# Row copies for the last scatters, an earlier split of the down bias, pad rows from two queues, and moved small operations of a Mamba and expert kernel

### Which function is being tuned?

```python
x = L0_attn_x                                   # (16, 512, 128) f32
x = x + layernorm(mamba(layernorm(x), ...))      # d_inner 256, 16 states, conv of 4 taps
x = x + layernorm(moe(layernorm(x), ...))        # 16 experts, top 4, MXFP4 weights
# mamba: h = dA * h + delta * B * u per state (a scan over 512 steps); y = sum_n C_n h_n + D u;
#        y * silu(res) @ out_w + residual
# moe:   logits -> top_k(4) -> softmax; gate, up (MXFP4 weights), GLU,
#        down projection + down bias, weighted sum over the four experts
```

### What was edited?

It has four parts.

- The unpacking of the expert weights moves from the set-up phase into the Mamba phase, under the preparation of batch 0. PE and ACT take the twelve transposes and stores in its slots 6, 8, 10 and 12. The codes use `hs` and `hc` as scratch.
- The scatters of batches 14 and 15 use copies of the rows, made by ACT in free buffers, one for each of the rounds 1 to 3 (the rows themselves serve round 0), so that no round waits for the one before. In the other batches two of the four scatters of a round stand in its first slot and none in its fourth.
- The down bias is split into its three bf16 parts in set-up, through DRAM into a tile of its own. The pad rows are written by SyncE's and ACT's queues, eight experts each.
- Of the scan stage's small operations two go from DVE to GpSimd (`pre_norm`, `post_xn`), one from DVE to ACT (`dl`, now a bias of four exponentials), `pos` goes to PSUM, `hp` and `slf` come ahead of the drive in slot 15, and `post_y` comes behind it in slot 2.

```diff
+WIDE = JT * ROW
+last_rows = {NB - 2: [spare[:, 0:WIDE], spare[:, WIDE:2 * WIDE], du[:, 0]...[:, 0:WIDE]],
+             NB - 1: [hc[:]...[:, k * WIDE:(k + 1) * WIDE] for k in range(TOPK - 1)]}
+UNPACKED = {6: (0, 1), 8: (2, 3), 10: (4, 5), 12: range(6, CHUNKS)}
...
 # SyncE
 load_x(0, xa[:], "xa_in")
 load_x(0, xb[:, 0], "xb_in")
+(loads of codes, scales and gate and up bias, from set-up)
+sp.dma_start(b3_d..., keep["bs3"][:]).then_inc(S["b3_out"], 16)
...
-with sp.Fori(0, NE) as e:
-    end = sp.value_load(endi[0:1, bass.ds(e, 1)], ...)
+for e in range(0, NE, 2):
+    end = sp.value_load(endi[0:1, e:e + 1], ...)
     sp.dma_start(rows_d[bass.ds(end, TILE), :]..., pad.bitcast(U32)).then_inc(S["padded"], 16)
...
 # ScalarE
 def post_exp(b):
-    act.wait_ge(S["d_ready"], b + 1)
-    nc.scalar.activation(ex[:], dl[:], ACT.Exp).then_inc(S["ex_ready"], 1)
+    act.wait_ge(S["top_ready"], b + 1)
+    nc.scalar.activation(nmax[:], top[:, :, 0], ACT.Copy, scale=-1.0).then_inc(S["nm_ready"], 1)
+    act.wait_ge(S["nm_ready"], b + 1)
+    for j in range(JT):
+        last = nc.scalar.activation(ex[:, j], top[:, j, 0:TOPK], ACT.Exp, bias=nmax[:, j:j + 1])
+    last.then_inc(S["ex_ready"], 1)
...
+def copy_rows(b):
+    act.wait_ge(S["rows_ready"], b + 1)
+    for dst in last_rows[b]:
+        nc.scalar.activation(dst...[:, :, 0:3 * DM], rows[:, b % 2, :, 0:3 * DM], ACT.Copy
+                             ).then_inc(S["copied"], 1)
+copy_rows(NB - 2)
+act.wait_ge(S["hc_ready"], NB * NS)
+nc.scalar.activation(keep["hs_wd"][:], keep["w_all"][:, 8 * CW:], ACT.Copy)
 for slot in range(NS):
     post(NB - 1, 1, slot)
-(the same copy into hs_wd; split of the down bias)
+copy_rows(NB - 1)
+for e in range(1, NE, 2):
+    (pad rows of expert e, by act.dma_start)
...
 # GpSimd
+def pre_shift(b, p):      # mr1 = -(mean * rr1), two operations, in slot 11
+def post_shift(b):        # m3 = -(mean * rr3), two operations, in slot 8
+def scatter_wide(b, p):
+    for i, k in enumerate((1, 2, 3, 0)):
+        pool.wait_ge(S["copied"], (TOPK - 1) * (b - NB + 2) + min(i + 1, TOPK - 1))
+        words = last_rows[b][k - 1]... if k else rows...[:, p]
+        nc.gpsimd.tensor_scalar(words[:, :, ID], idb[:], k, None, ALU.add)...
+        nc.gpsimd.tensor_copy(words[:, :, WEIGHT].bitcast(F32), wts[:, p, :, k])...
+        for j in range(JT):
+            nc.gpsimd.indirect_dma_start(rows_d, ..., words[:, j, :], None
+                                         ).then_inc(S["sc_last"], 16)
 def batch(b, p):
     for n in range(NS):
         scaled_state(b, n)
         if not early(b, 2):
-            scatter(b - 2, p, n // JT, n % JT)
+            k, j = n // JT, n % JT
+            if j == 0:
+                scatter(b - 2, p, k, 0)
+                scatter(b - 2, p, k, 1)
+            elif j < JT - 1:
+                scatter(b - 2, p, k, j + 1)
...
-for b in range(NB - 2, NB):
-    for i in range(JT * TOPK):
-        scatter(b, b % 2, i // JT, i % JT)
+for b in (NB - 2, NB - 1):
+    scatter_wide(b, b % 2)
...
 # VectorE
-def pre_norm(b, p): ...      # slot 14
-def post_xn(b): ...          # slot 9
 def post_hot(b):
-    nc.vector.tensor_tensor(dl[:], top[:, :, 0:TOPK], top[:, :, 0:1].to_broadcast(...),
-                            ALU.subtract).then_inc(S["d_ready"], 1)
 def post_sum(b):
+    pos = pQ[:, 2 * JT * NE:3 * JT * NE]...
     ...
+    nc.vector.tensor_tensor(hp[:], hot[:], pos..., ALU.mult).then_inc(S["rk_done"], 1)
+    nc.vector.tensor_reduce(slf[:], hp[:]..., AX.X, ALU.add).then_inc(S["post"], 1)
 def light(b, p, n):
-    if n == 2: post_y(b - 1, 1 - p)
 def heavy(b, p, n):
+    if n == 2: post_y(b - 1, 1 - p)
+unpack()                     # after pre_stats(0, 0)
+dve.wait_ge(S["stored"], CHUNKS)
 drive(0, 0, 0)
-(end of the phase: split of the down bias, five operations of 96 or 32 partitions x 2048)
...
 # TensorE, batch 0's preparation
 for slot in range(NS):
     first_of(-1, 1, slot, True, False)
     second_of(-1, 1, slot, True, False)
+    for c in UNPACKED.get(slot, ()):
+        turn_weights(c)
```

More of the change, by code:

```diff
@@ L92, in sem @@
             return ctx.enter_context(nc.semaphore(name))
[L94 to L101, removed]
-        ow_sum, ow_done = sb("ow_sum", [P, HALF]), sem("ow_done")
[L103 to L110, removed]
+        cw = sb("cw", [P, DI, TAPS])
+        ow_sum, ow_done = sb("ow_sum", [P, HALF]), sem("ow_done")
+        made, w_in, a_exp, sel_made = (sem(n) for n in ("made", "w_in", "a_exp", "sel_made"))
+        NW = 17
+        bsp, bsr, bs_done = sb("bsp", [P, NE]), sb("bsr", [P, NE]), sem("bs_done")
         block = ctx.enter_context(nc.Block())
@@ L114, in _ @@
         def _(sp):
[L115 to L134, removed]
             def load(dst, src, slow=False):
@@ L152, in _ @@
             load(keep["rtb"][:], rt_b.rearrange("(o e) -> o e", o=1).to_broadcast([P, NE]))
-            sp.wait_ge(loaded, 4 * 16)
+            load(bsp[:], d_bias.rearrange("e (q c) -> (e q) c", c=NE))
+            sp.wait_ge(w_in, NW * 16)
         @block.gpsimd
@@ L177, in _ @@
             nc.gpsimd.memset(keep["onesb"][:], 1.0)
+            nc.gpsimd.memset(keep["bds"][:], 0.0)
             nc.gpsimd.memset(keep["eps_col"][:], EPS)
@@ L275, in _, with mamba_phase @@
                                         None, ALU.mult)
+            bs3 = keep["bs3"]
+            nc.vector.tensor_copy(bs3[:, 0], bsp[:]).then_inc(bs_done, 1)
+            dve.wait_ge(bs_done, 1)
+            nc.vector.tensor_tensor(bsr[:], bsp[:], bs3[:, 0], ALU.subtract).then_inc(bs_done, 1)
+            dve.wait_ge(bs_done, 2)
+            nc.vector.tensor_copy(bs3[:, 1], bsr[:]).then_inc(bs_done, 1)
+            dve.wait_ge(bs_done, 3)
+            nc.vector.tensor_tensor(bs3[:, 2], bsr[:], bs3[:, 1], ALU.subtract)
             dve.wait_ge(a_exp, 1)
             nc.vector.tensor_scalar(keep["a_neg"][:], keep["a_neg"][:], -1.0, None, ALU.mult)
[L279 to L290, removed]
         @block.scalar
         def _(act):
[L294 to L297, removed]
             act.wait_ge(w_in, NW * 16)
             nc.scalar.activation(keep["a_neg"][:], keep["a_neg"][:], ACT.Exp).then_inc(a_exp, 1)
-def mamba_phase(nc, keep, x, d_bias, rows_d, x1_d, c_d):
+def mamba_phase(nc, keep, x, moe, b3_d, rows_d, x1_d, c_d):
     ident, identb = keep["ident"], keep["identb"]
@@ L397, in mamba_phase @@
             "p (s c) -> p s c", s=2)
-        hc_free = hc[:].rearrange("p r l -> p (r l)")
-        bdf, bdr = hc_free[0:96, 0:NE * DM], hc_free[0:96, NE * DM:2 * NE * DM]
-        bdm = az[:].bitcast(BF16)[0:96, :]
-        bds = keep["cs_bd"][:].bitcast(BF16)[0:96, 0:NE * DM]
+        WIDE = JT * ROW
+        spare = xsr[:, 0].rearrange("p w h l -> p (w h l)").bitcast(BF16)
+        last_rows = {
+            NB - 2: [spare[:, 0:WIDE], spare[:, WIDE:2 * WIDE],
+                     du[:, 0].rearrange("p h l -> p (h l)").bitcast(BF16)[:, 0:WIDE]],
+            NB - 1: [hc[:].rearrange("p r l -> p (r l)").bitcast(BF16)[:, k * WIDE:(k + 1) * WIDE]
+                     for k in range(TOPK - 1)]}
         pD = ctx.enter_context(nc.psum_tensor("pD", [P, HALF * L], F32))
         pP, pQ = bank("pP"), bank("pQ")
-        names = """w_pool xa_in xb_in x1_ready x1_out
+        g_blk, g_scl, u_blk, u_scl, d_blk, d_scl, g_bias, u_bias = moe
+        CB = CW // 2
+        raw = keep["hs_wd"][:]
+        codes_w = raw.bitcast(U32)[:, 0:1536]
+        scl_w, scl8 = raw.bitcast(U32)[:, 1536:1632], raw.bitcast(U8)[:, 6144:6528]
+        scl32 = raw.bitcast(I32)[:, 1632:2016]
+        part = raw.bitcast(U32)[:, 2016:4064].rearrange("p (i c) -> p i c", i=4)
+        raw = hc[:].rearrange("p r l -> p (r l)")
+        lo8, hi8 = raw.bitcast(U8)[:, 0:6144], raw.bitcast(U8)[:, 6144:12288]
+        wq = raw.bitcast(BF16)[:, 6144:8192].rearrange("p (u c) -> p u c", u=2)
+        wps = [pD[:, i * L:(i + 1) * L].bitcast(BF16) for i in range(2)]
+        w_all = keep["w_all"]
+        LOADS = (4, 4, 2)
+        UNPACKED = {6: (0, 1), 8: (2, 3), 10: (4, 5), 12: range(6, CHUNKS)}
+        names = """loaded loaded_g loaded_u loaded_d link quant turned stored w_pool xa_in xb_in x1_ready x1_out
             pre var_ready r1_ready r12_ready m12_ready h_ready hT_ps hT_ready xs_ps xs_ready res_ps
@@ L466, in _ @@
             load_x(0, xb[:, 0], "xb_in")
+            for m, (blk, scl, done) in enumerate(((g_blk, g_scl, S["loaded_g"]),
+                                                  (u_blk, u_scl, S["loaded_u"]))):
+                for h in range(FH):
+                    dst = codes_w[:, m * CB:(m + 1) * CB].rearrange(
+                        "p (e h c) -> p e h c", e=NE, h=FH)[:, :, h, :]
+                    sp.dma_start(dst, blk[:, h * P:(h + 1) * P, :].rearrange("e p c -> p e c")
+                                 ).then_inc(done, 16)
+                    dst = scl_w[:, m * 32:(m + 1) * 32].rearrange(
+                        "p (e h c) -> p e h c", e=NE, h=FH)[:, :, h, :]
```

(170 more changed lines are left out.)

168 lines of the change are left out of this document (56 added, 112 removed).

### Where does the old version spend its time?

One profiled execution on the slowest core, in us unless ns is written; L12 is line 12 of the kernel. 1 busy time (PEld: TensorE's weight loads), 2 busy tenths in 40 slices (PEclk: granted clock), 3 DMA queues, 4 the chain that ended last, 5 costly groups with the idle time before them and its releaser, 6 DMA issues. The chain is left out here.

```text
span 1886.6 us, 27151 instructions
## 1 busy us (share of the span) xinstructions
PE 1469.5 (78%) x6976; PEld 839.7 (45%) x6976; DVE 1598.2 (85%) x2487; ACT 1001.3 (53%) x1795; POOL 1205.3 (64%) x979
## 2 busy tenths in 40 slices
PE   2687887787877978778787788765059999999967
PEld 2233333333332333333333333322049998999932
DVE  6299999999999999999999999998537777777747
ACT  3565564654645546455465654542136666676611
POOL 2065577676776767667776677776647766677720
PEclk8799898888988989888898888989579999999989
DMA  5112122221222222222122222221323443444468
GB/s 56 62 68 84 55 100 74 100 81 70 100 82 93 78 70 102 74 97 80 70 102 76 97 78 77 89 91 49 115 81 115 119 116 113 119 119 119 123 216 296
DMA packets 138864, 184.25 MB, mean 98 GB/s; under 512 B 47152, under 2 KB 113468, under 8 KB 130432
## 3 DMA queue, kind: packets, MB, share of 16 engines
q1 hardware_dynamic: 108768, 136.10, 23.0%
q0 software_dynamic: 21504, 42.26, 6.5%
q10 hardware_dynamic: 8448, 4.20, 0.7%
HBM read 127.98 MB, written 56.59 MB: 98 GB/s over the span
## 5 line engine op out<-in xcount | busy, mean ns | idle before, releaser
L741 POOL TENSOR_TENSOR hc<-hs_wd,cs_bd 128x1024 f32<-128x1024 f32 x256 | 603.5, 2358 | 269.3 <-DVE hs_wd L857 259.5
L857 DVE TENSOR_TENSOR_SCAN hs_wd<-dA,pD 128x1024 f32<-128x1024 f32 x256 | 584.7, 2284 | 6.8
L1161 PE MATMUL pY<-hc,ident 128*128 128x512 f32 x1024 | 560.4, 670 | 2.8 <-POOL hc L741 2.8
L1372 POOL DMA_INDIRECT expert_out<-yo,xr x288 | 289.2, 1004 | 128.9 <-issue 95.0
L846 DVE TENSOR_TENSOR pD<-du,pB 128x1024 f32<-128x1024 f32 x256 | 313.2, 1224 | 17.5
L769 POOL DMA_INDIRECT expert_rows<-rows,slu x256 | 269.4, 1052 | 85.3 <-issue 44.5
L616 ACT ACTIVATE dA<-delta,a_neg 128x512 f32<-128x512 f32 x256 | 183.2, 716 | 240.0 <-DVE hs_wd L857 139.7
L1161 PEld LDWEIGHTS pY<-hc,ident 128*128 128x128 f32 x1024 | 214.8, 214 | 204.8 <-issue 192.9
L1152 PE MATMUL pB<-bcs,sel 96*128 96x512 bf16 x256 | 107.6, 421 | 244.2 <-DVE pD L846 243.6
L1433 DVE TENSOR_SCALAR ut<-pU,bu 128x256 f32<-128x256 f32 x288 | 126.5, 479 | 128.2 <-PE pU L1501 127.9
L1152 PEld LDWEIGHTS pB<-bcs,sel 96*128 96x128 bf16 x256 | 25.5, 100 | 377.8 <-DVE pD L846 338.9
(11 more groups left out here) (189 smaller groups left out, 1962.2 us busy)
## 6 DMA issues: line engine op xcount, KB each, us to landing
cs_bd<-c_rows SPq DMA_DIRECT2D x64, 1024.0 KB, 4.8
xr<-expert_rows SPq DMA_DIRECT2D x144, 194.0 KB
yk<-expert_out SPq DMA_DIRECT2D x16, 1024.0 KB, 8.0
expert_out<-yo,xr POOLq DMA_INDIRECT x288
xa<-in_L_attn_x_dram SPq DMA_DIRECT2D x16, 256.0 KB, 2.7
xb<-in_L_attn_x_dram SPq DMA_DIRECT2D x16, 256.0 KB, 3.2
x_mid<-x1s SPq DMA_DIRECT2D x16, 256.0 KB, 2.3
expert_rows<-rows,slu POOLq DMA_INDIRECT x256, 2.5
```

What stands on the lines that cost most here:

```text
L741: nc.gpsimd.tensor_tensor(hc[:, n % RING].rearrange("p (h l) -> p h l", h=HALF), hs[:, n % RING].rearrange("p (h l) -> p h l", h=HALF), cs ...
L857: nc.vector.tensor_tensor_scan(hs[:, n % RING], dA[:, n % RING], pD[:], 0.0, ALU.mult, ALU.add).then_inc(S["h_done"], 1)
L1161: last = mm(pY[:, h * L:(h + 1) * L], ident[:], hc[:, n % RING, h * L:(h + 1) * L], start=(n == 0), stop=(n == NS - 1))
L1372: nc.gpsimd.indirect_dma_start(yk_d, bass.IndirectOffsetOnAxis(ap=ids[:, u, sx, ID:ID + 1], axis=0), yo[:, u % 4, sx, :], None, bounds_che ...
```

### How fast was the old version?

| what | us |
|---|---|
| median of 3 runs (1885.18 to 1892.24) | 1887.13 |
| the profiled execution, its own time | 1888.46 |
| span of the profile | 1886.6 |
| first load of x is issued (Mamba phase starts) | 39.22 |
| first and last scan start | 86.3, 1301.6 |
| first write of an id for the last two batches' scatters | 1308.69 |
| last of those scatters starts | 1380.13 |
| first row tile of the expert phase is loaded | 1386.17 |
| busy in the span: PE, DVE, ACT, POOL | 1469.5, 1598.2, 1001.3, 1205.3 |

### What was predicted before the run?

DVE was taken to set the scan stage's pace, with PE bounding the expert phase. About 4.7 us a batch over 15 batches give 70; 70 + 9 (start) + 18 (end) = 97, hence 1790 us, between 1763 and 1825.

### Faster or slower?

Faster: a run takes 4.9% less time than it did.

| | before | after |
|---|---|---|
| median, us | 1889.68 (1885.18 to 1896.12, 4 runs) | 1797.36 (1796.95 to 1798.3, 4 runs) |
| ratio to before | 1 | 0.951 (95% interval 0.9479 to 0.9541) |
| span of the profile | 1886.6 | 1795.1 |
| start to first scan | 86.3 | 76.6 |
| first scan to last scan | 1215.3 | 1153.3 |

The kernel is faster by 92 us. By the profiles 62.0 us of it lie in the scan stage, 20.3 behind it and 9.7 ahead of it; the expert phase stays as it was. The first and last starts of the scans and the first start of the tile loads, in both traces, give the last four rows.

What follows compares the result with a forecast made beforehand.

Steps and rivals of the forecast that it cites:

- The start gives 9 us: Set-up loses the unpacking: first x load from 39.22 to about 19, 11 us taken back for transposes and stores, 9 kept.
- The end gives 18 us: 32 scatters after the scans, without the roughly 2 us DMA wait per round: 51 us instead of 72, 18 left.
- m, dl, mr and hp free 5.7 us a batch: Scan stage, DVE: m, dl, mr leave and hp reads PSUM, ending waits for GpSimd: 1.88 + 1.93 + 1.15 + 0.76 us.
- y gives only 0.3 us a batch: Scan stage: y's 1.5 us wait for PE mostly hidden behind the drive, but PE nearly full in slots 1 to 6.
- GpSimd meets delta, du or rest now and then: Scan stage: GpSimd, with more work and less idle time, sometimes meets these DVE operations; 1.3 us a batch taken back.
- The way to a slower kernel: GpSimd falls behind the ring of four, DVE waits 8 us a batch more than it gains: about 1900 us; slower 0.03.

### Why the time fell as predicted, and which step missed

The main cause of the measured 92 us is that DVE, which sets the pace of the scan stage, waits less for GpSimd; 62.0 us of the 92 lie in that stage. A batch has 16 slots, one for each state; in each DVE scans and GpSimd then multiplies the state with C, a product of 2.4 us. Between the scans DVE does small operations: m and mr (shifts of two norms), dl, topf and hot (routing), hp (places in the experts' lists), rest (what the bf16 copy of a row leaves over). Such an operation, where its inputs both lie in SBUF, does not end before a product of GpSimd that it meets. An extra product of 128x4, placed where GpSimd's 2.4 us product runs, took 1.15 us with two SBUF inputs and 0.16 with one input in PSUM. Taking such operations off DVE (m 24.7 us, dl 24.3, mr 16.3) or giving them an input in PSUM (hp 10.8) freed 76.1 us, of which 31.1 came back as waits of three other such operations, topf, hot and rest. 18.7 us of y's wait for PE went too. With its input in PSUM hp ran wholly beside a product in 15 batches and took 0.41 us, so that it is the operand that freed it and not its new place. With m, mr and dl put back alone the kernel took 1837.4 instead of 1797.4 us. The Trainium skill, "SBUF — State Buffer", section "Who interferes with whom", states this as an exclusive lock on a pair of ports: a DVE instruction with two SBUF inputs contends with a GpSimd instruction that reads SBUF, and one with at most one SBUF input, outside the modes that use two ports, doesn't. The two probes agree with it, 1.15 against 0.16 us.

The prediction, point by point:

- *The start gives 9 us: the first load of x moves by 20, and 11 come back from the transposes.* 9.7 measured: the load went from 39.22 to 17.70, which is 21.5, and 11.8 came back.
- *The end gives 18 us.* 20.3 measured. The scatters take 50 us, against 51 forecast. With the row copies left out, so that the rounds wait for each other again, the kernel took 1813.4 us, 16 more, and the stretch behind the scans 11.5 more. That the rounds' waits alone carried the step was thus too much said; the other 9 us of the stretch came with what else changed there and were not told apart.
- *m, dl, mr and hp free 5.7 us a batch, about 85 us.* Right in the mechanism, 76.1 us in size, though dl's 24.3 moved on to its neighbours (below). The 5.7 came from the middle of the stage, and over all batches m and dl had a mean of 1.65 and 1.62 us instead of 1.88 and 1.93.
- *y gives only 0.3 us a batch, 4.5 in all, because PE is nearly full.* 18.7 us of wait went. With y put back ahead of the drive the kernel still took 1797.8 us, and y did not wait: moving y gave nothing, and this step too missed in size and in reason. By the traces y's wait went together with a stretch of low granted clock on PE: before the change y waited in ten of 15 batches, and in just these the clock in slot 1 was 0.50 to 0.70, where the others had 1.00; after it, it was 0.97 to 1.00 in all. Why that stretch went was not tested.
- *GpSimd meets delta, du or rest now and then and gives 1.3 us a batch back, about 20 us.* This is the step that failed. 31.1 us came back at topf, hot and rest. The removal of dl gained nothing in slot 13: dl, topf, hot and rest took 3.08 us a batch before, and topf, hot and rest 3.53 after. The wait does not belong to the operation, but to the place: GpSimd starts slot 13's product 3.4 us behind the scan in the batch that was read, since slot 12 holds the head of a round of scatters, now with two scatters, and in each of the 15 batches one of the three waits until the product is over (rest in ten, hot in four, topf in one). With the scatters one slot later, and nothing else changed, topf, hot and rest fell to 1.93 us a batch and the kernel to 1773.2 us.

The two misses in the scan stage, 14 us too little at y and 11 too little given back, nearly cancel; with the 9 us too much for the freed operations the stage came out at 62 instead of 70 us, and the whole at 92 instead of 97. That the sum came so near is in part luck. The way to a slower kernel that the prediction feared, DVE waiting for a GpSimd that falls behind, did not come: DVE's idle time ahead of its scans was 6.8 us before and 7.3 after.

### What carries over to other kernels?

Where DVE and GpSimd work side by side, look for tiny DVE operations with two SBUF inputs that take a microsecond or more: their length is the rest of GpSimd's instruction, and one operand in PSUM, or another engine, takes it away. But removing one such operation pays only if no other of its kind follows in the same slot; otherwise the wait moves to the next, and it is the start of GpSimd's instruction that has to move. Sum the waits over the slot, with all its operations, and not over the operation.

### What did the runs show of the hardware?

- A cast of one input, 128x16 from uint32 to f32, waits like an operation with two SBUF inputs: topf took 2.27 us on average in the kernel with the extra SBUF operation, where it was the first to meet the product in 14 of 15 batches, and 0.16 to 0.17 where it met none. The Trainium skill, "SBUF — State Buffer", section "Who interferes with whom", counts casts among the operations that can take the shared pair in a fast mode; the trace agrees.
- A reduction did not wait: slf, which sums 256 columns from SBUF, ran wholly beside a product in 15 batches after the change and took 0.42 us, as it did before where no product ran; picked, beside a product in part, took 0.58 to 0.59 us. The same section says that reductions never contend on this chip, and the trace agrees.
- Which of the two waits hangs on who comes first, but the profile shows GpSimd's product later than DVE meets it. After the change, in one slot 13 hot started 0.71 us ahead of the product and took 0.43 us; in another it started 0.62 us ahead, would have been done before the product's recorded start, and still ended behind its end.

```profile
710.71 0.43 DVE L960 TENSOR_TENSOR hot<-iota_e,topf 128x256 f32<-128x256 f32 x1
...
711.42 2.36 POOL L722 TENSOR_TENSOR hc<-hs_wd,cs_bd 128x1024 f32<-128x1024 f32 x1
...
1076.34 0.96 POOL L772 DMA_INDIRECT expert_rows<-rows,slu  x1 [0.30 <-issue]
1076.70 3.28 DVE L960 TENSOR_TENSOR hot<-iota_e,topf 128x256 f32<-128x256 f32 x1
1077.32 2.37 POOL L722 TENSOR_TENSOR hc<-hs_wd,cs_bd 128x1024 f32<-128x1024 f32 x1
```

  In all eight traces the border lies at 0.68 us. Of the operations with two SBUF inputs (m, mr, dl, hot, rest, delta, du, wts, hp before the change, the extra one) and of topf, the 207 that started less than that ahead of the product's recorded start or beside the product, up to 0.2 us before its end, all ended behind it; 73 starts of topf and hot 0.68 to 1.1 us ahead were done in at most 0.50 us. The section cited above says that whoever issues first has the pair for its whole instruction and the other blocks; the traces agree if the product issued some 0.68 us before its recorded start, which is an inference from these starts. The product's duration was 2.33 to 2.44 us in every trace, whether a DVE operation met it or not.
- The drive and the scan, which have one input in PSUM, kept means of 1.22 and 2.28 us in every kernel, whatever GpSimd did.
